# Gated attention scores: fp32 matmuls on row halves in place of 16-bit parts, and normalisations on GpSimd

## The diff under test

Queries are normalised on GpSimd into an fp32 tile. TensorE turns that and the context once each, in fp32. ScalarE copies the turned keys, and copies the turned queries four times, each with a 0/1 mask per partition that keeps one head of each half. The scores of four heads are then one fp32 matmul of 64 rows by 512 columns, one on each row half. The second normalisation moves from VectorE to GpSimd, and VectorE's `add` has one instruction less. The order of heads becomes 4r + t.

```diff
+    cf[:, CF_H:CF_H + 4] = p[:, None] % 64 // DH1 == np.arange(4)
...
-        pqk, po, pv = ps(st, "pqk_c", (P, NH1 * P), BF16), ps(st, "po_c"), ps(st, "pv_c")
+        pqk, po, pv = ps(st, "pqk_c"), ps(st, "po_c"), ps(st, "pv_c")
...
-                def keys(i, k, h):
...
+                def query(i, k, h):
+                    wait(g, s["qk_t"], i - 1)
+                    g.tensor_scalar(qn[:, k, :], xs[:, i, :], mvx[:, i, 0:1], mvx[:, i, 1:2], ALU.subtract, ALU.mult).then_inc(s["q_ready"], 1)
...
+                def norm2(i, k, h):
                     g.wait_ge(s["var2"], i + 1)
                     g.tensor_tensor(rsb[:, k, :], mvb[:, k, 1:2], half[:], ALU.pow).then_inc(s["rstd2"], 1)
+                    wait(g, o["stored"][k], 16 * h)
+                    wait(g, o["xn_t"], i - 1)
+                    g.wait_ge(s["rstd2"], i + 1)
+                    g.tensor_scalar(o["xn"][:, k, :], xs[:, i, :], mvb[:, k, 0:1], rsb[:, k, :], ALU.subtract, ALU.mult).then_inc(o["xn_ready"], 1)
+                skewed(B, [(2, query), (0, values), (-4, norm2), (-2, root1)])
...
-                    yield from ch.step(v.tensor_scalar(hn[:], hh[:, k].rearrange("p h d -> p (h d)"), mv[:, k, 0:1], rs[:, k, :], ALU.subtract, ALU.mult))
-                    yield from ch.step(v.tensor_tensor(hn[:], hn[:], lnsc[:], ALU.mult))
-                    yield from ch.step(v.tensor_tensor(xv, xv, hn[:], ALU.add))
+                    yield from ch.step(v.scalar_tensor_tensor(hn[:], hh[:, k].rearrange("p h d -> p (h d)"), mv[:, k, 0:1], lnsc[:], ALU.subtract, ALU.mult))
+                    yield from ch.step(v.scalar_tensor_tensor(xs[:, i, :], hn[:], rs[:, k, :], xs[:, i, :], ALU.mult, ALU.add))
...
-                skewed(B, [[(0, products), (-2, divide), (-6, dve_top(v, o)), (-3, add), (2, query)], (-4, norm2)])
+                skewed(B, [[(0, products), (-2, divide), (-6, dve_top(v, o)), (-3, add)]])
...
+                def operands(i, k, h):
+
+                    act.wait_ge(s["qk_t"], i + 1)
+                    wait(act, s["s_done"], 2 * i - 2)
+                    nc.scalar.activation(kT[:, k % 2, :], pqk[:, P:2 * P], ACT.Copy)
+                    for t in range(4):
+                        last = nc.scalar.activation(qM[:, k % 2, t, :], pqk[:, 0:P], ACT.Copy, scale=cf[:, CF_H + t:CF_H + t + 1])
+                    last.then_inc(s["qk_ready"], 1)
...
-                skewed(B, [(0, decays), (1, lambda i, k, h: operand(0, i, k)), (-1, weighted), (-5, act_xnT(act, o)),
-                                (1, lambda i, k, h: operand(1, i, k)), (2, repeats)], slots=4)
+                skewed(B, [(0, decays), (-1, weighted), (-5, act_xnT(act, o)), (1, operands)], slots=4)
...
+                def turn(i, k, h):
+                    pe.wait_ge(s["q_ready"], i + 1)
+                    wait(pe, s["qk_ready"], i)
+                    nc.tensor.transpose(pqk[:, P:2 * P], cx[:, i, :], ident)
+                    nc.tensor.transpose(pqk[:, 0:P], qn[:, k % 2, :], ident).then_inc(s["qk_t"], 1)
...
                 def scores(i, k, h):
-                    pe.wait_ge(s["qk_ready"], 2 * i + 2)
+
+                    pe.wait_ge(s["qk_ready"], i + 1)
                     for r in range(2):
                         wait(pe, s["C_ready"], 2 * i + r - 1)
-                        for t in range(4):
-                            last = mm(pq[r][:, t * P:(t + 1) * P], kT[:, k, 2 * t + r, :], qT[:, k, 2 * t + r, :], start=True, stop=True)
-                        last.then_inc(s["s_done"], 1)
+                        rows = slice(HR * r, HR * r + HR)
+                        mm(pq[r][:], kT[rows, k % 2, :], qM[rows, k % 2, :, :].rearrange("p t n -> p (t n)"), start=True, stop=True).then_inc(s["s_done"], 1)
...
-                skewed(B, [(0, exponents), (-2, turn_out), (0, scores), (-6, pe_score(pe, o, 1)),
-                               (1, lambda i, k, h: turn(0, i, k)), (-1, weigh), (1, lambda i, k, h: turn(1, i, k)),
-                               (-5, pe_xnT(pe, o))], slots=4)
+                skewed(B, [(0, exponents), (-2, turn_out), (0, scores), (-6, pe_score(pe, o, 1)), (1, turn), (-1, weigh),
+                           (-5, pe_xnT(pe, o))], slots=4)
```

More of the change, by code:

```diff
@@ L28 @@
 BIG = 1e9
-CF_ID, CF_UPI, CF_IOTA, CF_P, CF_E, CF_THR, CF_J, CF_U, CF_W = 0, 128, 256, 384, 385, 641, 897, 897 + NT, 897 + 2 * NT
+CF_ID, CF_UPI, CF_IOTA, CF_P, CF_E, CF_THR, CF_J, CF_U, CF_H, CF_W = 0, 128, 256, 384, 385, 641, 897, 897 + NT, 897 + 2 * NT, 901 + 2 * NT
 CB_ID, CB_UPS, CB_ONE, CB_TRI, CB_SEL, CB_T, CB_SELM, CB_W = 0, 128, 256, 384, 512, 544, 608, 616
@@ L1023, in _ @@
                 turn_parts(1)
-    QR = 6 * DH1
     with ExitStack() as st:
-        qn, qr, kr = sb(st, "qn_c", [P, P]), sb(st, "qr_c", [P, P]), sb(st, "kr_c", [P, P])
-        qx = sb(st, "qx_c", [P, 2, NH1, QR], BF16)
-        kx = sb(st, "kx_c", [P, 2, NH1, QR], BF16)
+        qn = sb(st, "qn_c", [P, 2, P])
         vx = sb(st, "vx_c", [P, 2, NH1, 32])
-        qT = sb(st, "qT_c", [QR, 4, NH1, P], BF16)
-        kT = sb(st, "kT_c", [QR, 4, NH1, P], BF16)
+        qM = sb(st, "qM_c", [P, 2, 4, P])
+        kT = sb(st, "kT_c", [P, 2, P])
         D = sb(st, "D_c", [P, 2, 2, 4 * P])
@@ L1045, in build @@
         pq = [ps(st, f"pq{r}") for r in range(2)]
-        pqk, po, pv = ps(st, "pqk_c", (P, NH1 * P), BF16), ps(st, "po_c"), ps(st, "pv_c")
+        pqk, po, pv = ps(st, "pqk_c"), ps(st, "po_c"), ps(st, "pv_c")
         o = router_buffers(st, 1)
-        names = ("init", "k_parts", "kx_ready", "vx_ready", "qx_ready", "qk_t", "qk_ready", "d_done", "D_ready", "s_done", "C_ready",
-                 "h_done", "ao_ready", "out_t", "h_read", "pool_step", "q_step", "h_step", "var1", "rstd1", "var2", "rstd2", "x_step")
+        names = ("init", "vx_ready", "q_ready", "qk_t", "qk_ready", "d_done", "D_ready", "s_done", "C_ready",
+                 "h_done", "ao_ready", "out_t", "h_read", "h_step", "var1", "rstd1", "var2", "rstd2", "x_step")
         s = {n: sem(st, n + "_c") for n in names}
@@ L1062, in _ @@
                 g.wait_ge(s["init"], 1)
-                c = lambda i: cx[:, bass.ds(i, 1), :].rearrange("p a (h d) -> p (a h) d", d=DH1)
-                def keys(i, k, h):
[L1066 to L1073, removed]
+                def query(i, k, h):
+                    wait(g, s["qk_t"], i - 1)
+                    g.tensor_scalar(qn[:, k, :], xs[:, i, :], mvx[:, i, 0:1], mvx[:, i, 1:2], ALU.subtract, ALU.mult).then_inc(s["q_ready"], 1)
                 def values(i, k, h):
                     wait(g, s["h_done"], i - 1)
-                    g.tensor_copy(vx[:, k, :, 0:DH1], c(i)).then_inc(s["vx_ready"], 1)
+                    g.tensor_copy(vx[:, k, :, 0:DH1], cx[:, i, :].rearrange("p (h d) -> p h d", d=DH1)).then_inc(s["vx_ready"], 1)
                 def root1(i, k, h):
@@ L1081, in root1 @@
                     g.tensor_tensor(rs[:, k, :], mv[:, k, 1:2], half[:], ALU.pow).then_inc(s["rstd1"], 1)
-                def root2(i, k, h):
+                def norm2(i, k, h):
                     g.wait_ge(s["var2"], i + 1)
                     g.tensor_tensor(rsb[:, k, :], mvb[:, k, 1:2], half[:], ALU.pow).then_inc(s["rstd2"], 1)
-                skewed(B, [(2, keys), (0, values), (-3, root2), (-2, root1)])
+                    wait(g, o["stored"][k], 16 * h)
[3 more added lines that the diff above has]
+                skewed(B, [(2, query), (0, values), (-4, norm2), (-2, root1)])
             @block.vector
             def _(v):
[L1090 to L1105, removed]
                 def products(i, k, h):
@@ L1120, in divide @@
                     ch = Chain(v, s["h_step"], i, 6)
[L1121 to L1124, removed]
+                    yield from ch.step(v.scalar_tensor_tensor(den[:], ov[:, :, DH1], -1.0, enm[:, i, :], ALU.mult, ALU.max))
+                    yield from ch.step(v.tensor_tensor(den[:], ov[:, :, DH1], den[:], ALU.max))
                     yield from ch.step(v.tensor_scalar(den[:], den[:], NORM_EPS, None, ALU.add))
                     yield from ch.step(v.reciprocal(den[:], den[:]))
-                    v.tensor_tensor(hh[:, k].rearrange("p (t r) d -> p r t d", r=2),
-                                    ov[:, :, 0:DH1].rearrange("p (r t) d -> p r t d", r=2),
-                                    rt(den[:]).unsqueeze(3).broadcast_to([P, 2, 4, DH1]), ALU.mult).then_inc(s["h_read"], 1)
+                    v.tensor_tensor(hh[:, k], ov[:, :, 0:DH1], den[:].unsqueeze(2).broadcast_to([P, NH1, DH1]), ALU.mult).then_inc(s["h_read"], 1)
                     yield
@@ L1138, in add @@
                     v.wait_ge(s["rstd1"], i + 1)
-                    xv = xs[:, bass.ds(i, 1), :].rearrange("p a d -> p (a d)")
-                    ch = Chain(v, s["x_step"], i, 5)
-                    yield from ch.step(v.tensor_scalar(hn[:], hh[:, k].rearrange("p h d -> p (h d)"), mv[:, k, 0:1], rs[:, k, :], ALU.subtract, ALU.mult))
```

(32 more changed lines are left out.)

## The computation

```python
qk = jnp.einsum('hsd,htd->hst', qh, kh) / np.sqrt(DH)      # 8 heads, DH = 16
C = qk * D_mat                                             # D_mat = exp(log_D - max_log_D), from the gates
normalizer = jnp.maximum(jnp.abs(C.sum(axis=-1, keepdims=True)), jnp.exp(-max_log_D))
h = jnp.einsum('hst,htd->hsd', C / (normalizer + EPS), vh)
h = h.transpose(1, 0, 2).reshape(Slen, D)
mu = h.mean(axis=-1, keepdims=True)
var = h.var(axis=-1, keepdims=True)
return (h - mu) / jnp.sqrt(var + LN_EPS) * ln_scale
```

## Where the time went without the edit

| what | value |
|---|---|
| time, median of 3 runs | 1316.94 us (1316.28 to 1318.11) |
| the profiled execution: time / span | 1316.3 us / 1314.5 us |
| mean granted TensorE clock over the span | 0.896 |
| first start to last start of the score product (L1114), 32 samples in 64 instructions | 685.3 to 840.3 us |
| busy over the whole span: TensorE / VectorE / ScalarE / GpSimd | 78% / 65% / 43% / 42% |
| idle before the score product on VectorE, all 64 | 4.8 us for TensorE, 4.1 us for ScalarE |
| VectorE, five instructions of `query`, per sample (730 to 790 us: 452, 441, 278, 270, 252 ns) | 1693 ns |
| TensorE turning queries into `qT_c`'s source, 8 matmuls, one sample | 0.63 us |
| TensorE scores (L1215), 8 matmuls, one sample | 0.61 us |

### One profiled run, no edit

The page is one execution under the profiler, slowest core; times in us unless marked ns, Lnnn a source line. Parts: engine busy times, 40 slices in busy tenths (PEclk is TensorE's granted clock), DMA queues, the critical chain, the costliest instruction groups (busy, mean ns, idle before and its releaser), DMA issues. The chain is left out here.

```text
span 1314.5 us, 31241 instructions
## 1 busy us (share of the span) xinstructions
PE 1026.6 (78%) x10505; PEld 865.7 (66%) x10505; DVE 850.8 (65%) x3215; ACT 566.5 (43%) x1445; POOL 553.3 (42%) x874
## 2 busy tenths in 40 slices
PE   2777777777558787736958888657999999999991
PEld 1445445444257777636836666537999999999991
DVE  4688888886635555528959999964555555555543
ACT  1555555554124443411138777413444444444440
POOL 5244344331047777723414555303444444444430
PEclk9899999998569999975559999857999999999996
DMA  7211111100071111142200000000000000000015
GB/s 185 61 32 34 28 32 34 28 14 16 2 280 48 50 49 49 49 131 86 62 0 8 16 14 16 19 0 19 27 26 25 26 25 26 25 26 26 25 20 198
DMA packets 65821, 60.44 MB, mean 46 GB/s; under 512 B 16352, under 2 KB 53440, under 8 KB 65664
## 3 DMA queue, kind: packets, MB, share of 16 engines
q1 hardware_dynamic: 49296, 39.79, 9.7%
q0 software_dynamic: 9088, 18.63, 4.7%
q10 hardware_dynamic: 7280, 0.03, 0.3%
HBM read 42.82 MB, written 15.60 MB: 44 GB/s over the span
## 5 line engine op out<-in xcount | busy, mean ns | idle before, releaser
L764 PE MATMUL pm_f<-in_f,w_f 128*128 128x128 f32 x3408 | 414.0, 279 | 8.7 <-ACT in_f L786 7.5
L764 PEld LDWEIGHTS pm_f<-in_f,w_f 128*128 128x128 f32 x3408 | 398.5, 194 | 15.2 <-issue 13.3
L786 ACT ACTIVATE in_f<-pm_f,b_f 128x128 f32<-128x128 f32 x852 | 243.5, 369 | 373.6 <-PE pm_f L764 373.6
L811 DVE COPY w_f<-wts 128x512 f32 (+1 forms) x355 | 213.1, 603 | 127.5 <-issue 105.4
L740 POOL DMA_INDIRECT results<-y_f,dst x142 | 143.8, 1013 | 238.6 <-DVE y_f L819 221.7
L736 POOL DMA_INDIRECT xg_f<-normed,src x142 | 171.3, 1206 | 136.9 <-issue 39.9
L774 PE MATMUL pm_f<-w_f,in_f 128*128 128x128 f32 x1136 | 153.0, 279 | 1.0 <-DVE y_f L819 1.0
L774 PEld LDWEIGHTS pm_f<-w_f,in_f 128*128 128x128 f32 x1136 | 141.2, 195 | 1.3 <-ACT in_f L786 1.3
L819 DVE TENSOR_TENSOR y_f<-pm_f,b_f 128x128 f32<-128x128 f32 x142 | 40.7, 286 | 131.7 <-PE pm_f L774 129.8
L415 DVE TENSOR_REDUCE mx<-p 128x4 f32<-128x512 f32 x128 | 82.5, 686 | 56.6 <-PE p L505 56.5
L752 PE MATMUL pt_f<-cf,xg_f 128*128 128x128 f32 x142 | 43.1, 304 | 53.6 <-DMA xg_f<-normed,src 52.2
(11 more groups left out here) (245 smaller groups left out, 1939.1 us busy)
## 6 DMA issues: line engine op xcount, KB each, us to landing
wts<-in_L_ffn_W SPq DMA_DIRECT2D x8, 1024.0 KB, 13.9
wts<-in_L_ffn_W SPq DMA_DIRECT2D x2, 2048.0 KB, 8.7
wts<-in_L_ffn_W SPq DMA_DIRECT2D x16, 256.0 KB, 5.8
normed<-xn SPq DMA_DIRECT2D x64, 64.0 KB, 1.5
yg_b<-results SPq DMA_DIRECT2D x32, 128.0 KB, 2.0
wts<-results SPq DMA_DIRECT2D x8, 512.0 KB, 6.5
xg_f<-normed,src POOLq DMA_INDIRECT x142, 2.9
results<-y_f,dst POOLq DMA_INDIRECT x142, 2.3
```

Source lines behind the costliest of these rows:

```text
L764: last = mm(to, wb[n][:, k, c * F + f * P:c * F + (f + 1) * P], act_in[n][:, k, c * P:(c + 1) * P], start=c == 0, stop=c == chunks - 1)
L786: last = nc.scalar.activation(act_in[n + 1][:, k, f * P:(f + 1) * P], pmm[n][:, f * P:(f + 1) * P], fn, bias=bb[n][:, k, f:f + 1])
L811: v.tensor_copy(wb[n][:, k, :], frm)
```

## A guess before measuring

VectorE bound the kernel at 5.05 us a sample; after the change a TensorE and ScalarE loop of 3.9 us, 4.2 with semaphores, becomes the period. Saving 0.85 us times 32, 27 us, gives 1290 us, range 1276 to 1306.

## Measured

The kernel now needs 0.55% less time.

The changed kernel took 1310.41 us, median of 9 runs (1306.35 to 1312.62), against 1316.94 us of the kernel before in 9 runs (1313.96 to 1322.2). The ratio is 0.9945, 95% interval 0.9927 to 0.9963: about 7 us faster, a quarter of the 27 us that were forecast.

A forecast was written before the change was run, and what follows sets the result against it.

The forecast's parts named there:

- the 27 us that were forecast: Gated attention: a period shorter by 0.85 us a sample, times 32, is 27 us off the kernel.
- the shorter period that was forecast: Gated attention: the period of a sample falls from 5.05 us to about 4.2 us.
- VectorE set the pace before, and what it would have left: Gated attention: VectorE, busy 29.79 of 30 us, sets 5.05 us a sample; after losing work it has 3.6 us left.
- the two row halves of the fp32 scores work side by side: Attention scores on TensorE: four passes of 512 columns, row halves in parallel, take 0.9 us rather than 1.7.
- such a tail of 0.2 us: TensorE score passes: some 0.2 us of the 0.63 us for a 256-column pass at 1.2 GHz is tail.
- The new loop: Gated attention on TensorE and ScalarE: the listed terms run before the next scores, about 3.9 us, 4.2 with semaphores.
- the forecast loop: Gated attention: scores, router, turns and weighing on TensorE, then ScalarE's copies, 4.2 us with semaphores, becomes the period.
- the 0.3 us added for semaphores: Gated attention: semaphores raise the loop through TensorE and ScalarE from about 3.9 us to 4.2 us.
- TensorE was put at 3.6 us a sample: Gated attention: TensorE's work is 3.6 us a sample, or over 6 at the lower clock.
- The forecast of the slower side: Gated attention: TensorE, with waits, stays at the lower clock, over 6 us a sample, about 1350 us; chance of slower 0.06.
- the row halves work one after the other: Attention scores on TensorE: row halves in sequence instead of side by side would still give about 1306 us.
- GpSimd was missized: Gated attention: GpSimd stays near 2.6 us a sample.

## Review

### Why the prediction was right in direction and wrong in size

**Main cause.** The change took a third of VectorE's work out of the gated attention, 29.8 to 21.0 us busy of each 30, and a loop of waits kept the time. In the changed kernel the period of a sample is 5.10 us, against 5.05 before. The loop runs: attention scores on TensorE, both score products on VectorE, the router's index search queued behind them, TensorE's turn of the normalised tile that waits for this search, ScalarE's copies of turned keys and queries behind the copy of that turn, next scores. With only the router's matmul and index search put ahead of the scores and products, the changed kernel took 1291.7 us, 18.8 us less than its 1310.4, and a period of 4.48 us; with the turn of the weighted values also put behind the scores, 1281.7 us and 4.15 us. The same two reorderings on the kernel before took 1317.7 us beside 1317.6: there VectorE was the bound. The direction came out right by luck: the shorter period that was forecast did not come, and the 7 us come from a faster filling of the pipeline, told below.

**That VectorE set the pace before, and what it would have left: right.** 3.6 us a sample were forecast; 20.97 us of 30 in a period of 5.10 are 3.56 us.

**That the two row halves of the fp32 scores work side by side: right, with the duration too small.** The scores were put at 0.9 us; the four passes took 1.13 us, and the first product could start 1.16 us after the scores. In the timeline the first two passes, one on each half, took 0.70 us and all four 1.13, so a second pass on the same half adds 0.43 us, as reckoned, and 0.27 us stand beside the two. The forecast had split off such a tail of 0.2 us and then left it out of the 0.9; its rows gave durations alone, and no row showed the tail. One after the other, four passes would be about 2.0 us (an estimate from these figures: four times 0.43 and 0.27). The Trainium skill, "TensorEngine Tiling (Array Packing)", section "Key Properties", says that different tiles can load weights and multiply in parallel; the trace agrees, with 1.13 us for the four. The same section says that a change of the tiling mode drains the engine. The weight load behind the scores stood 0.76 us with no releaser shown, which may be such a drain or the passes themselves; no run here tells them apart.

**The step that failed: "The new loop is then scores 0.9, router and turns 0.5, weighing 0.65, and on ScalarE weighted 0.35, xnT 0.25 and five copies 1.2".** It took ScalarE's copy of the turned tile (xnT) as ready when weighing ended. It was not. Weighing was issued at 743.05 us and took 0.64 us, but the turn began at 744.63 us, after 0.93 us of idle on TensorE, released by the index search on VectorE. With the two reorderings that take the other waits away, the forecast loop was measured at 4.15 us, where 4.2 was forecast, and the kernel at 1281.7 us. The loop was real, but its total is in part luck: TensorE took 1.06 us from the scores to the next weight load where 0.9 stood, the turns 0.58 for 0.5 (router and turns), weighing 0.71 for 0.65 and the five copies 1.36 for 1.2, against 0.44 for the two copies before them where 0.6 stood, and the 0.3 us added for semaphores covered the difference. TensorE was put at 3.6 us a sample; it was busy 29.11 of 30 us there, 4.03 a sample, so its own order allowed little more. A prediction needs the longest loop, and I had followed one through TensorE and ScalarE without asking what each PSUM tile on it still waited for on VectorE. Two such waits were written in the code of the kernel before: the turn of a normalised tile waits until the scores of the last have been read, and the turn of the weighted values until the last were divided.

**The change itself lengthened the loop.** In the kernel before, the same loop had slack; these are its rows in the timeline:

```profile
743.00 0.61 PE L1215 MATMUL pq<-qT_c,kT_c 96*128 96x128 bf16 x8
...
743.70 0.69 DVE L1114 SCALAR_TENSOR_TENSOR C_c<-pq,D_c 128x512 f32<-128x512 f32 x1
...
744.31 1.02 ACT L1162 ACTIVATE qT_c<-pqk_c 96x1024 bf16<-96x1024 bf16 x1 [0.26 <-PE pqk_c L1207]
...
745.82 0.16 DVE L251 FIND_INDEX8 topi<-topv,psR 128x8 uint32<-128x8 f32 x1
...
746.12 0.30 PE L229 MATMUL psR<-cf,xn 128*128 128x128 f32 x1
...
746.63 1.01 ACT L1162 ACTIVATE kT_c<-pqk_c 96x1024 bf16<-96x1024 bf16 x1
...
748.06 0.22 PE L1215 MATMUL pq<-qT_c,kT_c 96*128 96x128 bf16 x1
```

The copy of the queries was done at 745.33 us, well before the turn, and only the 1.01 us copy of the keys stood behind it; it ended at 747.64 us, 0.4 us before the next scores began. After the change all five operand copies stand behind that turn, 1.36 us in place of 1.0, and the scores take 1.16 us to the first product in place of 0.70. VectorE's part from the first product to the index search shrank only from 2.12 to 1.76 us, because the work that left VectorE mostly stood elsewhere in its order. Together the loop grew from about 4.65 us (5.05 less the slack of 0.4) to 5.10 us. That this is where the old bound of 5.05 had been is a coincidence. This sum is read from two traces; no run put the single terms back.

**The forecast of the slower side didn't come.** It was that TensorE, with waits in the loop, would stay at the lower clock, for about 1350 us. The granted clock was 1.00 in every stretch from 700 to 820 us, the higher level of 2.4 GHz, though TensorE waits about 5.7 us of each 30. Nor did the row halves work one after the other, for which 1306 us had been put.

**GpSimd was missized without harm.** It was to stay near 2.6 us a sample; it had been 2.86 before (16.99 of 30 us) and was 2.98 after (17.50 of 30); the kernel with the normalisation back on VectorE took 1308.3 us, within the spread of 1310.4.

**What gain there was lies in the filling of the pipeline.** It was not in the forecast. Here are the first products of the first two samples, before the change and after it:

```profile
685.27 0.69 DVE L1114 SCALAR_TENSOR_TENSOR C_c<-pq,D_c 128x512 f32<-128x512 f32 x1 [4.44 <-PE pq L1215]
...
690.46 0.69 DVE L1114 SCALAR_TENSOR_TENSOR C_c<-pq,D_c 128x512 f32<-128x512 f32 x1 [2.39 <-ACT D_c L1169]
```

```profile
678.15 1.29 DVE L1092 SCALAR_TENSOR_TENSOR C_c<-pq,D_c 128x512 f32<-128x512 f32 x2 [6.15 <-PE pq L1179]
681.05 1.29 DVE L1092 SCALAR_TENSOR_TENSOR C_c<-pq,D_c 128x512 f32<-128x512 f32 x2 [1.61 <-PE pq L1179]
```

From GpSimd's first instruction of the stage to the first product it is 9.0 us before and 5.9 after, 3.1 us less: the first queries take one instruction on GpSimd in place of five on VectorE, and the operands take one pair of turns and 1.3 us of copies in place of two turns in sequence with a copy of 1.02 us behind each. From the first sample's product to the seventh's it is 28.1 us before and 23.7 after, 4.4 us less, over half of it in the first step (5.19 to 2.90 us). In the steps behind these the changed kernel loses 1.3 us again, at a period of 5.10 beside 5.05. This is read from the two traces; no run takes it apart.

Before the router's part joins, the products of the changed kernel stood 4.40 us apart in place of 5.10:

```profile
693.03 0.69 DVE L1092 SCALAR_TENSOR_TENSOR C_c<-pq,D_c 128x512 f32<-128x512 f32 x1 [0.91 <-PE pq L1179]
...
697.43 0.69 DVE L1092 SCALAR_TENSOR_TENSOR C_c<-pq,D_c 128x512 f32<-128x512 f32 x1 [0.92 <-PE pq L1179]
```

That is not all gain. The kernel before also ran faster at its start, 4.38 us from its fourth sample to the fifth (698.90 to 703.28 us); its next two steps took 5.14 and 4.93 us, where the changed kernel took 4.40 and 4.39.

### What to carry to other kernels

When a change takes work off the bounding engine, the new period is the longest loop through the semaphores wherever that is longer than the largest remaining sum of one engine (here 5.10 us a sample, beside 4.13 busy on TensorE and 3.56 on VectorE). So for each PSUM tile and single buffer on the way, write down which instruction of which engine must have read it, and what stands ahead of that instruction in its engine's order. Small, early-ready work such as a router's index search belongs ahead of the long waits in an in-order queue, not behind them. The start of the pipeline, before all parts have joined, shows in the trace what the period would be without the late ones: here 4.40 us stood there, beside 5.10 later. It says nothing of why. In the changed kernel the late part cost a wait, and with the router's part moved ahead the period was 4.48 us; in the kernel before, where 4.38 us stood beside 5.05, VectorE was full once all parts had joined (29.79 of 30 us), and the same new order brought nothing.

### What the runs showed of the hardware

- GpSimd took 802 ns for a 128x128 fp32 tensor-scalar operation with two per-partition operands, where VectorE took 347 ns (452 ns for the one of the queries).
- Four fp32 passes of 64 rows by 512 columns, two on each row half, took 1.13 us together, each with a mean of 641 ns. The first half was not ready earlier for being issued first: the product on VectorE that needs only the first half started 1.16 us after the scores. In the trace the passes start in pairs, at 741.40 and 741.41 us and at 741.94 and 741.94, and it is the two of the second pair that raise the semaphore, one for each matmul: the first passes of both halves ran before either's second.
- Four ScalarE copies of 128x128 fp32 with a per-partition scale took 1.15 us together, though the mean of one is shown as 385 ns: they overlap, and a sum of means would be 1.54 us.
